# Mean and variance of five of eight pairs by VectorE's statistics instructions, in a graph attention kernel with layer norm

## The edit

For pairs 0 to 4, VectorE takes statistics of each finished residual (`spread`, one instruction for each of the pair's two batches), and in `variance` aggregates them into mean and variance and writes the negated mean and the variance with epsilon. The residual of the pairs in the stages becomes a plain add with no row sum. ScalarE's `square` for these pairs is gone; pairs 5 to 7 keep the sum and the squares.

```diff
--- before.py
+++ after.py
@@ -117,6 +117,8 @@
         var_eps = [sb(f"var_eps{s}", [P, 2]) for s in range(2)]
         rstd = [sb(f"rstd{s}", [P, 2]) for s in range(2)]
         offset = [sb(f"offset{s}", [P, 2]) for s in range(2)]
+        stats = [sb(f"stats{s}", [P, 2, 6]) for s in range(2)]
+        moments = [sb(f"moments{s}", [P, 2, 2]) for s in range(2)]
 
 
         with ExitStack() as setup:
@@ -267,6 +269,7 @@
 
         last_normalised = [sem(f"last_normalised{i}") for i in range(5)]
         last_mean, last_squared = sem("last_mean"), sem("last_squared")
+        stats_done, moments_done, own_neg_mean = sem("stats_done"), sem("moments_done"), sem("own_neg_mean")
         own_mean = sem("own_mean")
         last_var, last_rstd = sem("last_var"), sem("last_rstd")
 
@@ -976,12 +979,13 @@
 
                 q, s, t = r * 4 + k, k % 4, k % 2
                 act.wait_ge(residual_done, q * 2 + 2)
+                act.wait_ge(own_neg_mean, pairs - 3)
                 if there(r, k - 2):
                     act.wait_ge(offset_done, q - 1)
                 if q == 0:
                     act.wait_ge(m_split, M_PARTS)
                 nc.scalar.activation(neg_mean[t][:, :], x_sum[t][:, :], ACT.Copy, scale=-1.0 / d).then_inc(mean_done, 1)
-                act.wait_ge(mean_done, q + 1)
+                act.wait_ge(mean_done, 1)
                 for b in range(2):
                     last = nc.scalar.activation(squares[b][:, :], x_in[s][:, b, :], ACT.Square, bias=neg_mean[t][:, b:b + 1],
                                                 accum_out=square_sum[t][:, b:b + 1])
@@ -1021,8 +1025,6 @@
                     x_hi_a11(r, k + 4)
                 if j == 1 and there(r, k + 1):
                     y_hi_first_slot(r, k + 1)
-                if there(r, k - 2):
-                    square(r, k - 2)
                 if there(r, k + 4):
                     x_hi_s123(r, k + 4)
                 if there(r, k):
@@ -1209,14 +1211,12 @@
             copy_alpha(r, 1)
             p_high(r, 0)
             y_hi_first_slot(r, 2)
-            square(r, -1)
             v_c11(r, 1)
             y_c11(r, 3)
             normalise(r, -1)
             act.wait_ge(v_done, (n - 2) * EACH + NTH[A11])
             nc.scalar.copy(last_a21[0], raw[1][:, 0, :].rearrange("p (c n) -> p c n", c=2)).then_inc(last_x_hi, 1)
             y_hi_second_slot(r, 2)
-            square(r, 0)
             y_hi_d_c21(r, 3)
 
             v_rest(r, 1)
@@ -1438,18 +1438,34 @@
 
                 q, s, t = r * 4 + k, k % 4, k % 2
                 dve.wait_ge(x_loaded[s], (r + k // 4 + 1) * 16)
-                if there(r, k - 2):
-                    dve.wait_ge(mean_done, q - 1)
                 for b in range(2):
                     dve.wait_ge(attn_done, q * 2 + b + 1)
-                    nc.vector.scalar_tensor_tensor(out=x_in[s][:, b, :], in0=attended[b], scalar=0.0, in1=x_in[s][:, b, :],
-                                                   op0=ALU.add, op1=ALU.add, accum_out=x_sum[t][:, b:b + 1]
-                                                   ).then_inc(residual_done, 1)
+                    add(x_in[s][:, b, :], attended[b], x_in[s][:, b, :]).then_inc(residual_done, 1)
+
+            def spread(r, k):
+
+                q, s, t = r * 4 + k, k % 4, k % 2
+                for b in range(2):
+                    dve.wait_ge(residual_done, q * 2 + b + 1)
+                    nc.vector.bn_stats(stats[t][:, b, :], x_in[s][:, b, :]).then_inc(stats_done, 1)
 
             def variance(r, k):
 
                 q, t = r * 4 + k, k % 2
-                dve.wait_ge(squared, q + 1)
+                if q < pairs - 3:
+                    dve.wait_ge(stats_done, q * 2 + 2)
+                    for b in range(2):
+                        last = nc.vector.bn_aggr(moments[t][:, b, :], stats[t][:, b, :])
+                    last.then_inc(moments_done, 1)
+                    if there(r, k - 2):
+                        dve.wait_ge(offset_done, q - 1)
+                    dve.wait_ge(moments_done, q + 1)
+                    nc.vector.tensor_scalar(neg_mean[t][:, :], moments[t][:, :, 0], -1.0, 0.0, ALU.mult, ALU.add
+                                            ).then_inc(own_neg_mean, 1)
+                    nc.vector.tensor_scalar(var_eps[t][:, :], moments[t][:, :, 1], 1.0, EPS, ALU.mult, ALU.add
+                                            ).then_inc(var_done, 1)
+                    return
+                dve.wait_ge(squared, 1)
                 nc.vector.tensor_scalar(var_eps[t][:, :], square_sum[t][:, :], 1.0 / d, EPS, ALU.mult, ALU.add
                                         ).then_inc(var_done, 1)
 
@@ -1484,6 +1500,7 @@
                     y_c11_low(r, k + 2)
                 if there(r, k - 1):
                     residual(r, k - 1)
+                    spread(r, k - 1)
                 if there(r, k):
                     v_c21_add(r, k)
                     mask_second(r, k)
@@ -1666,6 +1683,7 @@
             second_low(1, 1)
             second_low(1, 2)
             residual(0, 0)
+            spread(0, 0)
             m_lo_of(S3, mt[:, m_t3, :, :], 6)
             x_lo_part(0, 5, A12, S1, 3, x_lo_a)
             for k in range(2, 4):
@@ -1708,7 +1726,6 @@
                                         ).then_inc(own_mean, 1)
 
             dve.wait_ge(x_loaded[1], rounds * 16)
-            dve.wait_ge(mean_done, pairs - 4)
             residual_one(pairs - 3, 0, x_in[1], x_sum[1], attended[0])
             divide(r, 2)
             residual_one(pairs - 3, 1, x_in[1], x_sum[1], attended[1])
@@ -1737,7 +1754,6 @@
             dve.wait_ge(last_c11_hi, 1)
             low(v_lo[1][:, 0:HALF], y_a[:, 0:HALF], v_hi[1][:, 0:HALF]).then_inc(last_c11_lo, 1)
             dve.wait_ge(x_loaded[2], rounds * 16)
-            dve.wait_ge(mean_done, pairs - 3)
             residual_one(pairs - 2, 0, x_in[2], x_sum[0], tail_attended[0])
             dve.wait_ge(last_exp, 2)
             nc.vector.reciprocal(last_row_inv[:, :], last_row_sum[:, :]).then_inc(last_inv, 1)
@@ -1760,7 +1776,7 @@
             dve.wait_ge(last_v_hi, 3)
             low(v_lo[1][:, 3 * HALF:2 * d], v_c[:, 0:HALF], v_hi[1][:, 3 * HALF:2 * d]).then_inc(last_v_lo, 1)
             dve.wait_ge(x_loaded[3], rounds * 16)
-            dve.wait_ge(mean_done, pairs - 2)
+            dve.wait_ge(mean_done, 1)
             for b in range(2):
                 residual_one(pairs - 1, b, x_in[3], x_sum[1], attended[b])
                 mean_one(1, b, pairs * 2 - 1 + b)
```

## The computation

```python
output = jnp.einsum('bni,io->bno', feature, weight)
q = jnp.einsum('bni,io->bno', feature, wq)
k = jnp.einsum('bni,io->bno', feature, wk)
alpha = jnp.einsum('bno,bmo->bnm', q, k)
alpha = jnp.maximum(alpha, 0.0) * (graph != 0).astype(alpha.dtype)
alpha = jax.nn.softmax(alpha, axis=1)
attn = jnp.einsum('bnm,bmo->bno', alpha, output)
y = x + attn                      # x is the feature: (128, 128, 512) float32
m = jnp.mean(y, axis=-1, keepdims=True)
v = jnp.var(y, axis=-1, keepdims=True)
out = (y - m) / jnp.sqrt(v + 1e-05)
```

## Where the time went without the edit

| what | before |
|---|---|
| time, median of 2 runs | 137.18 us (137.12 to 137.24) |
| time of the profiled execution | 135.83 us |
| its span on the slowest core | 134.0 us |
| TensorE busy (matmul) | 123.9 us, 92% |
| VectorE busy | 106.8 us, 80% |
| ScalarE busy | 84.8 us, 63% |
| GpSimd busy | 76.1 us, 57% |
| ScalarE's squares, L986 | 12 of 716 ns, and 12 reads of the sum of 187 ns |

### Its profile

How to read it: one execution, slowest core, us unless ns; L and a number is a source line. 1 busy time by engine, 2 the same in 40 slices (tenths; PEclk the granted TensorE clock), 3 DMA queues, 4 the chain that set the end, 5 groups by cost and what they waited for, 6 DMA issues and landing times.

```text
span 134.0 us, 2299 instructions; the slowest of 8 cores (132.8 to 134.0 us)
## 1 busy us (share of the span) xinstructions
PE 123.9 (92%) x751; PEld 112.3 (84%) x751; DVE 106.8 (80%) x236; ACT 84.8 (63%) x210; POOL 76.1 (57%) x90
## 2 busy tenths in 40 slices
PE   6899999998999999779999999999999999999910
PEld 2378898877999989579999999999999999998800
DVE  0198789599997799999689589879937786999861
ACT  4231778687214785833885698478465899868740
POOL 0000003999999999938499537345032656822980
PEclk9999999999999999986999999999999999999995
DMA  4999998200000037054229100731267055047084
GB/s 98 312 279 361 285 251 291 86 0 0 0 0 5 2 101 293 0 189 163 73 88 306 38 11 14 194 109 39 95 148 182 15 166 147 0 158 160 2 308 160
DMA packets 7707, 17.18 MB, mean 128 GB/s; under 512 B 656, under 2 KB 1680, under 8 KB 7696
## 3 DMA queue, kind: packets, MB, share of 16 engines
q1 hardware_dynamic: 7552, 16.78, 40.7%
q10 hardware_dynamic: 144, 0.26, 0.5%
HBM read 12.85 MB, written 4.19 MB: 127 GB/s over the span
## 4 chain that ended last, share of the span: by engine, by line
PE 76%; DVE 11%; DMA 4%; ACT 3%; issue 2%; POOLq 1%; POOL 0%; ACTq 0%; DVEq 0%
PE banks L447 62%; PE banks L789 8%; PE banks L698 5%; DMA wqk_raw<-in_wqk 4%; DVE wy_lo L1288 3%; DVE xo_lo L1288 3%; DVE a_lo_t L1288 1%; PE banks L710 1%; ACT wy_hi L1117 1%; DVE x_in L1699 1%; POOLq L81 1%; ACT wy_hi L1072 1%; DVE m_lo L1288 1%; ACT xo_hi L855 1%; ACT wy_hi L1092 0%
## 5 line engine op out<-in xcount | busy, mean ns | idle before, releaser
L447 PE MATMUL banks<-xo_hi,m_hi 128*128 128x256 f32 (+1 forms) x88 | 27.9, 317 | 0.3 <-DVE a_lo_t L1288 0.3
L447 PE MATMUL banks<-xo_lo,m_hi 128*128 128x256 f32 (+1 forms) x88 | 27.8, 316 | 0.0
L447 PE MATMUL banks<-xo_hi,m_lo 128*128 128x256 f32 (+1 forms) x88 | 27.8, 316 | 0.0
L447 PE MATMUL banks<-wy_hi,xo_hi 128*128 128x384 f32 (+1 forms) x80 | 26.1, 327 | 1.8 <-DVE wy_lo L1288 1.8
L447 PE MATMUL banks<-wy_hi,xo_lo 128*128 128x384 f32 (+1 forms) x80 | 26.0, 325 | 0.0
L447 PE MATMUL banks<-wy_lo,xo_hi 128*128 128x384 f32 (+1 forms) x80 | 26.0, 325 | 0.0
L447 PEld LDWEIGHTS banks<-xo_hi,m_hi 128*128 128x128 f32 x88 | 16.9, 192 | 1.8 <-issue 0.8
L447 PEld LDWEIGHTS banks<-xo_hi,m_lo 128*128 128x128 f32 x88 | 17.0, 194 | 1.1
L447 PEld LDWEIGHTS banks<-xo_lo,m_hi 128*128 128x128 f32 x88 | 17.0, 193 | 1.0
L447 PEld LDWEIGHTS banks<-wy_hi,xo_hi 128*128 128x128 f32 x80 | 15.1, 189 | 2.5 <-DVE wy_lo L1288 2.2
L447 PEld LDWEIGHTS banks<-wy_lo,xo_hi 128*128 128x128 f32 x80 | 15.1, 189 | 0.2
(11 more groups left out here) (166 smaller groups left out, 325.1 us busy)
## 6 DMA issues: line engine op xcount, KB each, us to landing
x_in<-in_x SPq DMA_DIRECT2D x8, 512.0 KB, 5.1
raw<-in_xt SPq DMA_DIRECT2D x6, 512.0 KB, 4.6
out_y<-x_in SPq DMA_DIRECT2D x6, 512.0 KB, 4.1
wqk_raw<-in_wqk SPq DMA_DIRECT2D x4, 512.0 KB, 6.4
w_raw<-in_w SPq DMA_DIRECT2D x2, 512.0 KB, 11.9
wqk_raw<-in_xt SPq DMA_DIRECT2D x2, 512.0 KB, 5.3
adj_in<-in_adjt SPq DMA_DIRECT2D x8, 128.0 KB, 4.3
out_y<-x_in SPq DMA_DIRECT2D x3, 256.0 KB, 2.1
```

Of the source, the lines that this page charges most:

```text
L447: last = nc.tensor.matmul(to, lt[:, c, :], rt[:, c, :], start=opens and c == n == 0, stop=c == 1 and n == 2, skip_group_check=not opens)
```

## On the chip

The kernel now needs 1.8% more time.

The changed kernel takes 139.3 us (median of 12 runs) beside 136.94 us of the kernel before (10 runs): ratio 1.0179, 95% interval 1.0147 to 1.0211, so about 2.4 us slower.

What follows compares the result with a forecast made beforehand. TensorE's matmuls were taken to bound the kernel from 57.9 us to the tail. Delay 1.5, less 0.35 waiting, less 0.7 slack gave a stall of about 0.4 us, +0.3 to +0.5 in sum: 137.6 us, range 136.8 to 138.6.

Steps and rivals of the forecast that it cites:

- The price: VectorE in each pair: two statistics passes over 128x512, each priced like the residual, 0.61 us, so 1.2 us; residual as long.
- The 0.3 us more: VectorE ahead of the next residual: two aggregations and two small operations instead of one, estimated at 0.3 us more.
- "No gain" from ScalarE: Ten squares, some 9 us, leave ScalarE, which is 63% busy and off the chain there: no gain.
- The first pair's statistics nearly fit: First pair's new VectorE statistics: claimed to nearly fit, with no size of their own.
- Most stages have the slack: VectorE idles there: Stages other than the tight odd one from 80 to 89 us: VectorE's idle time takes the new work.
- 1.5 us of delay for the odd one: Odd stage from 80 to 89 us: VectorE's new work delays it 1.5 us; TensorE stalls about 0.4 us.
- the sum on which the prediction reckoned 0.7 us of slack: Odd stage: VectorE's add at 87.93 ends at 88.3, TensorE wants it at 89.04, slack 0.7 us.
- The 0.35 us of waiting: Odd stage: VectorE's only waiting from residual to low part, 0.35 us, subtracted from the 1.5 us delay.
- Nothing is shortened at the tail: Tail: its three pairs keep the old way, so nothing is shortened there; no gain.
- the last odd stage that the prediction let nearly fit: Last odd stage: VectorE's new work claimed to nearly fit, with no size of its own.
- The other side: ScalarE, freed of 1.8 us per pair, delivers copies earlier, VectorE's order closes up, no stall: 137.0 us; no separate chance given.

## Afterwards

### Why the prediction was wrong

The prediction was 137.6 us with a range of 136.8 to 138.6; the time was 139.3. It had the direction, and the place in part; it put the loss at 0.4 us where it was 2.4. The step that failed is the slack that it gave VectorE: it let the new work cost time in one stage alone and put the first pair, the other stages and the tail at nothing. By the medians of eight cores, the stretch from the first residual to the attention of pair 1 grew by 1.3 us, the odd stage (from the attention of pair 2 to that of pair 3) by 1.1, and the two intervals behind, from the attention of pair 4 to that of pair 6, by 1.0 (there the code of the last three pairs begins, the tail). The median span of the cores grew by 3.0 us.

The main cause: VectorE got some 1.6 us of new work per pair (two statistics in 1.2 us, aggregation and small operations about 0.4 us) in stages in which it had almost no time free, so TensorE, which sets the pace, came to wait for VectorE's sums. With all of VectorE's statistics and aggregations left out the time was 0.9931 of before, on a chip at a partly lower clock, so nothing of the loss stays without this work.

Point by point:

- **The price was right.** It took a statistics instruction to cost as much as the residual of its size, 1.2 us for two, and the residual to stay as long without its sum. Measured: 1.2 us, and the same length. The 0.3 us more that it put for aggregating, without a row, holds in the stages, where the new operations take 0.41 us from start to start and the old one took 0.07 us; at the tail's start they take 1.0 us (below).
- **"No gain" from ScalarE: a small miss.** ScalarE lost 8.5 us of work, and with VectorE's statistics left out as well the kernel was 0.7% faster than before. How much of it ScalarE brought is open.
- **"The first pair's statistics nearly fit": wrong, and the largest miss.** It put this term at nothing without a row or a sum; the rows it used elsewhere are of the slowest core, 3. There the sum that the seventh product waits for was ready at 63.05 and TensorE came for it at 64.48, 1.43 us later. But on that core TensorE ran this stretch at a lower clock. Before the change, core 3 and then core 4 (stretch, its length, busy time and instructions of PE, PEld, DVE, ACT and POOL, granted clock, DMA):

```profile
57.92:62.50 4.58, 4.58 (x23) 4.56 (x24) 4.44 (x11) 1.46 (x4) 1.95 (x3) 0.65 0.74 258
```

```profile
58.14:62.50 4.36, 4.36 (x31) 4.34 (x32) 4.22 (x12) 1.52 (x5) 1.29 (x2) 1.00 0.85 230
```

  Core 3 did 23 matmuls in about the time in which core 4 did 31: for part of the stretch it was at the lower of its two levels, 1.2 and not 2.4 GHz, after a wait of 1.78 us; core 4 had come out of a wait of the same kind at 2.4 GHz. On the seven other cores the product began 0.05 to 0.44 us after the sum was ready, and on the three with 0.05 TensorE took it as soon as it was there. Which cores had slack hung on GpSimd: the low part `xo_lo` that VectorE makes just ahead of this sum took 1.22 us beside a GpSimd instruction on cores 0, 3, 5 and 7 and 0.69 us on the four others. With the change it took 1.22 us on seven of eight cores, and the eighth, core 0, had the shortest stretch (7.65 us, where the median was 8.20). Before, core 0 was one of the three; VectorE's sum and TensorE's product on it:

```profile
62.75 0.41 DVE L1291 TENSOR_TENSOR vt<-banks,vt 128x256 f32<-128x256 f32 x1
```

```profile
63.21 0.39 PE L447 MATMUL banks<-wr_hi,xo_hi 128*128 128x256 f32 x1
```

  Ready at 63.16, used at 63.21. So 1.2 us of statistics ahead of that sum became a stall. After, core 2:

```profile
64.73 0.39 PE L450 MATMUL banks<-wr_hi,xo_hi 128*128 128x256 f32 x1 [1.31 <-DVE vt L1291]
```

  With pair 0's statistics moved to where VectorE waits for ScalarE, and those of pairs 2 and 4 left out, this stretch was back at 6.71 to 7.44 us (before, 6.76 to 7.35 on the seven cores).
- **"Most stages have the slack: VectorE idles there": wrong.** The prediction took each stage for itself, with 1.5 us of delay for the odd one. But delay is carried on. Before, from 66.5 to 91.7 us on core 0, VectorE was idle for 1.78 and 1.26 us in two intervals of 12.63 us, part of it waits for ScalarE. Pair 2's residual began 1.1 to 1.5 us later behind its attention than before, and its own statistics came on top. The odd interval grew by 1.08 us, where 0.4 was predicted. Without pair 2's statistics it was still 12.98 us or more. TensorE's wait there was not for the sum on which the prediction reckoned 0.7 us of slack, but for the low part `wy_lo` ahead of it. Before (core 3), that was ready 6.81 us after the attention and used 0.90 us later; in the changed kernel (core 4) it was ready after 8.69 us. These 1.9 us are about 1.5 of lateness at the residual, 1.2 of pair 2's statistics and 0.3 by which a masking instruction took longer beside GpSimd, less 1.05 by which a subtraction took less, as it no longer ran beside GpSimd. The 0.35 us of waiting that the prediction took off the delay was not slack: VectorE waits there for ScalarE's copy of its own subtraction, so the wait moved along with the delay and stayed 0.35 us.
- **"Nothing is shortened at the tail" left out that something is lengthened there.** The last statistics are aggregated at the tail's start, and the interval from the attention of pair 5 to that of pair 6 had VectorE busy for 4.45 of 4.53 us. The interval ahead of it, which is the last odd stage that the prediction let nearly fit, and this one grew by 0.39 and 0.58 us; with pair 4's work alone left out both were back at 11.89 and 4.53 us. Some of that work cost more here than in the stages: the negated mean took 0.70 us beside a GpSimd instruction, where it took 0.17 in the stages, and the low part of the softmax ahead of the attention of pair 5 took 1.66 us instead of 1.10. After, core 2, VectorE and then GpSimd:

```profile
115.11 0.70 DVE L1463 TENSOR_SCALAR neg_mean<-moments 128x2 f32<-128x2 f32 x1
```

```profile
115.05 0.74 POOL L1797 TENSOR_TENSOR wy_lo<-yt,wy_hi 128x256 fp32r<-128x256 f32 x1 [1.64 <-ACT wy_hi L921]
```

- **The other side** it named, an order of VectorE that closes up behind an earlier ScalarE, did not come: VectorE's waits for ScalarE in the odd stage were 0.35 and 0.41 us in the changed kernel, as before (0.35 and 0.42).

A growth of some 0.14 us between the attentions of pairs 3 and 4 stays in every variant, also without any statistics; its cause was not sought. That the last 0.6 us, which stayed with the statistics of pair 0 moved and those of pairs 2 and 4 left out, come from the work of pair 1 and the aggregations is argued and not shown.

### What to carry to other kernels

An engine whose page says 80% busy can be full in the stages that matter: before moving work onto it, take its busy time in each interval of the engine that paces, add the new work and the handshakes, and carry what doesn't fit into the next one. Read slack on several cores: the slowest one may be slowest because its clock dipped just there, and then it shows a slack that the others don't have. Moving pair 2's statistics within the same interval freed nothing here; moving pair 0's into a wait of VectorE for ScalarE did.

### What the runs showed of the hardware

The same subtraction of 128x256 with both inputs in SBUF took 1.48 us beside a GpSimd instruction and 0.43 us alone. Before, core 3, VectorE and then GpSimd:

```profile
84.22 1.48 DVE L1337 TENSOR_TENSOR yt<-yt 128x256 f32<-128x256 f32 x1
```

```profile
84.13 1.29 POOL L1781 TENSOR_TENSOR wy_lo<-yt,wy_hi 128x512 fp32r<-128x512 f32 x1 [1.09 <-ACT wy_hi L908]
```

VectorE's started 0.09 us after GpSimd's and ended 0.28 us after it. In the changed kernel GpSimd's ran from 86.38 to 87.66 and VectorE's began at 88.18, so the statistics paid back about 1 us of their own delay by breaking up a collision; a masking instruction, 0.59 us instead of 0.29, ran into GpSimd's in its place. The Trainium skill, page "SBUF — State Buffer", section "Who interferes with whom", says that a VectorE instruction with two SBUF inputs contends with a GpSimd instruction that reads SBUF, and that the port pair they share is an exclusive lock. The trace agrees in the main: 1.48 us against 0.43, though the end came 0.28 us after GpSimd's, sooner than the whole 0.43. A delay on VectorE cost less than its length here (1.05 us less at this subtraction) or more (0.5 us at the negated mean in the tail), by which of GpSimd's instructions the work slid onto.
